# Attention block on eight cores: one exponential and one select over two PSUM banks, norms on VectorE, weights in row layout, a new order

## The diff under test

- Score pass: one `Exp` reads two neighbouring banks (128x1024), where two read one each; one causal select of GpSimd covers both. `PT` is ten pairs and no longer 21 banks. The maximum's instructions stay.
- Banks: the ring is one tensor of seven banks; `bank_plan` gives a step the bank (or neighbouring pair) that was filled longest ago. One semaphore counts all fills of TensorE, and one for each of ScalarE and VectorE counts what they have taken. A pair of the maximum is filled and freed as one.
- Norms: both halves of all eight on VectorE as (x - mean) * rstd; the step that adds epsilon is on VectorE, GpSimd does the power alone.
- Loads: all weights and x in the order in which each partition's row is contiguous; query and key weights as two loads, constants in one; modulation weights and gate rows have buffers of their own, not in `PT`. The output is written in the same row layout and put back on the host. The maxima go back in two DMAs per half, not four.
- The zero fill of the first sequence's queries moves from GpSimd to VectorE.
- The order of the steps is new throughout.

```diff
-load 0; stats1 0 0; warm 0; fill 1 0; load 4; norm1 0 0; silu; fill 0 0; stats1 0 1; xn_t 0 0; mod 0; warm 1; load 5;
-load 1; warm 2; load 7; mod_t 0; norm1 0 1; stats1 1 0; load 3; warm 3-4; proj 0 1 0; xn_t 0 1; proj 0 0 0; warm 5-6;
-proj 0 1 1; norm1 1 0; load 2; stats1 1 1; proj 0 0 1; warm 7; xn_t 1 0; fill 0 1; max 0 0; norm1 1 1; max 0 1-2;
-proj 1 1 0; stack 0 1 0; xn_t 1 1; stack 0 0 0; max 0 3; load 6; max 0 4; proj 1 0 0; load 8; fill 1 1; warm 8-9;
-stack 0 1 1; mod 1; max 0 5-7; warm 10; values 0 0; max 1 0-2; stack 0 0 1; values 0 1; max_t 0; gate; max 1 3-5;
...
+warm 0; stats1 0 0; fill 1 0; warm 1; load 0; load 4; silu; norm1 0 0; warm 2; mod 0; warm 3; stats1 0 1; mod_t 0;
+norm1 0 1; xn_t 0 0; fill 0 0; fill 1 1; load 8; warm 4; stats1 1 0; load 7; proj 0 1 0; warm 5; proj 0 0 0; xn_t 0 1;
+norm1 1 0; proj 0 0 1; load 5; xn_t 1 0; proj 0 1 1; fill 0 1; stats1 1 1; proj 1 0 0; warm 6; load 1-2; max 0 0;
+load 3; warm 7; load 6; norm1 1 1; load 11; load 10; max 0 1; stack 0 1 0; warm 8; max 0 2; proj 1 1 0; xn_t 1 1;
+mod 1; stack 0 0 0; max 0 3-5; values 0 1; max 0 6; load 9; max 0 7; values 0 0; max 1 0-1; stack 0 1 1; stack 0 0 1;
...
 def bank_plan(order):
...
+        if step[0] in PAIRED:
+            first = min(range(BANKS - 1), key=lambda w: sorted(filled_at[w:w + 2], reverse=True))
+            banks = [first, first + 1]
+        else:
+            banks = [min(range(BANKS), key=lambda w: filled_at[w])]
...
             def score(s, o, v):
-                for par in range(2):
-                    w, f = PLAN[("score", s, o, v, ("half", par))]
-                    k = 2 * (score_at[s] + SCORE_STEPS[s % 2] * o + v) + par
-                    act.wait_ge(bank_full[w], f + 1)
...
-                    if k >= PT_BANKS:
-                        act.wait_ge(pv_full, pv_before(k - PT_BANKS))
-                    fn(PT[:, k % PT_BANKS, :], W[w][:, :], ACT.Exp, scale=SCALE).then_inc(bank_taken[w], 1)
+                k = pt_pair(s, o, v)
+                act.wait_ge(filled, PLAN[("score", s, o, v)][1])
+                if k >= PT_PAIRS:
+                    act.wait_ge(pv_full, pv_before(k - PT_PAIRS))
+                fn(PT[:, k % PT_PAIRS, :, :], pair(("score", s, o, v)), ACT.Exp, scale=SCALE).then_inc(taken["act"], 1)
...
             def max_step(s, u):
...
-                    w, f = PLAN[("max", s, u, ("half", par))]
-                    dve.wait_ge(bank_full[w], f + 1)
...
+                dve.wait_ge(filled, PLAN[("max", s, u)][1])
...
-                    last.then_inc(bank_taken[w], 1)
+                last.then_inc(taken["dve"], 1)
...
+            def normalize(dst, src, m, ready):
+
+                dve.wait_ge(rstd_ready[m], 1)
+                for t in range(2):
+                    v.tensor_scalar(dst[:, t, :], src[:, t, :], mv[:, m, t, 0:1], rs[:, m, t:t + 1], ALU.subtract, ALU.mult)\
+                        .then_inc(ready, 1)
...
             def mask(s, o):
...
+                for v in range(3):
+                    pool.wait_ge(taken["act"], PLAN[("score", s, o, v)][2][1])
+                    heads = NP if v == 0 else 2
+                    part = PT[:, pt_slot(s, o, v), :, :].rearrange("p a (h q) -> p a h q", h=heads)[:, :, :, 0:P]
+                    g_.affine_select(out=part, in_=part, compare_op=ALU.is_ge, fill=0.0, base=0,
+                                     pattern=[[0, 2], [0, heads], [1, P]], channel_multiplier=-1).then_inc(masked, 1)
...
             def stats(m):
...
-                pool.wait_ge(ln_step[m], 2)
-                g_.tensor_scalar(nw[:, m, :], mv[:, m, :, 1], EPS, None, ALU.add).then_inc(ln_step[m], 1)
-                g_.tensor_scalar(nm[:, m, :], mv[:, m, :, 0], -1.0, None, ALU.mult)
                 pool.wait_ge(ln_step[m], 3)
-                g_.tensor_tensor(rs[:, m, :], nw[:, m, :], powers[:, :], ALU.pow).then_inc(ln_step[m], 1)
-                pool.wait_ge(ln_step[m], 4)
-                g_.tensor_tensor(nm[:, m, :], nm[:, m, :], rs[:, m, :], ALU.mult).then_inc(rstd_ready[m], 1)
+                g_.tensor_tensor(rs[:, m, :], nw[:, m, :], powers[:, :], ALU.pow).then_inc(rstd_ready[m], 1)
```

More of the change, by code:

```diff
@@ L87, in schedule, with adaln_attention_channel_mix_kernel @@
     return order
+TAKEN_BY = {"mod": "dve", "mod_t": "dve", "gate": "act", "xn_t": "act", "proj": "dve", "values": "act", "max": "dve",
+            "max_t": "dve", "score": "act", "head_t": "dve", "attn_t": "act", "out_proj": "dve", "xn2_t": "act", "key": "act",
+            "rec": "act", "value": "dve"}
+PAIRED = ("max", "score")
 def bank_plan(order):
-    takes = {"mod": 1, "mod_t": 1, "gate": 1, "xn_t": 1, "proj": 1, "values": 1, "max": 2, "max_t": 1, "score": 2, "head_t": 1,
-             "attn_t": 1, "out_proj": 1, "xn2_t": 1, "key": 1, "rec": 1, "value": 1}
-    plan, n = {}, 0
+    plan, fills, takes = {}, 0, {"act": 0, "dve": 0}
+    filled_at = [w - BANKS for w in range(BANKS)]
+    held, seen = {}, {"act": 0, "dve": 0}
     for step in order:
-        for k in range(takes.get(step[0], 0)):
-            plan[step + (("half", k),) if takes[step[0]] == 2 else step] = (n % BANKS, n // BANKS)
-            n += 1
+        if step[0] not in TAKEN_BY:
+            continue
+        if step[0] in PAIRED:
[3 more added lines that the diff above has]
+            banks = [min(range(BANKS), key=lambda w: filled_at[w])]
+        by = TAKEN_BY[step[0]]
+        fills += 1
+        for w in banks:
+            filled_at[w] = fills
+        takes[by] += 1
+        freed = {}
+        for w in banks:
+            if w in held:
+                was, at = held[w]
+                if at > seen[was]:
+                    freed[was] = seen[was] = at
+            held[w] = (by, takes[by])
+        plan[step] = (banks, fills, (by, takes[by]), freed)
     return plan
-def adaln_attention_channel_mix_kernel(nc, x, qk_w, v_w, o_w, r_w, k_w, c_w, mu, cond, mod_w, out):
+def adaln_attention_channel_mix_kernel(nc, x, q_w, k_w, v_w, late_w, small, mod1_w, mod2_w, out):
     f32, f32r, bf16 = mybir.dt.float32, mybir.dt.float32r, mybir.dt.bfloat16
@@ L121, in sem @@
             return ctx.enter_context(nc.semaphore(name))
[L124 to L128, removed]
+        qk_sb = sb("qk_sb", [P, 2, EC, E])
+        v_sb = sb("v_sb", [P, EC, E])
+        late_sb = sb("late_sb", [P, 4, EC, E])
+        o_sb, r_sb, k_sb, c_sb = (late_sb[:, n, :, :] for n in range(4))
+        gated_w = sb("gated_w", [P, 2, B, EC, E])
+        mod1_sb = sb("mod1_sb", [P, EC, 2 * E])
+        small_sb = sb("small_sb", [P, 2 * EC + EC * B])
         gate_sb = sb("gate_sb", [P, B, 2 * E])
@@ L131, in adaln_attention_channel_mix_kernel @@
         mod_rows = sb("mod_rows", [P, 2, P])
-        cond_sb, th_sb = (sb(n, [P, EC, B]) for n in ("cond_sb", "th_sb"))
+        th_sb = sb("th_sb", [P, EC, B])
         sT = sb("sT", [P, EC, QUARTER])
@@ L254, in squares @@
         def squares(e, eng, s):
-            w, f = PLAN[("key", s)]
-            e.wait_ge(bank_taken[w], f + 1)
+            by, n = PLAN[("key", s)][2]
+            e.wait_ge(taken[by], n)
             eng.tensor_tensor(ka, ka, ka, ALU.mult).then_inc(squared, 1)
[L260 to L275, removed]
         @block.sync
         def _(sp):
-            def rows(name):
-                return name.rearrange("(c p) f -> p c f", p=P)
             def load(what):
@@ new lines, in stack @@
+                sp.wait_ge(hi_ready, proj_at[("proj", b, which, j)] + 1)
+                for k in ((0, 1), (0, 2))[which]:
+                    sp.dma_start(dst[k:P:4, :, at].bitcast(f32), pieces[:, s % 2, which, 0, :, :])\
+                        .then_inc(stack_loaded[s][which], 16)
+                by, n = PLAN[("proj", b, which, j)][2]
+                sp.wait_ge(taken[by], n)
+                k = (2, 1)[which]
+                sp.dma_start(dst[k:P:4, :, at].bitcast(f32), pieces[:, s % 2, which, 1, :, :])\
+                    .then_inc(stack_loaded[s][which], 16)
@@ L443, in max_step @@
                             pe.wait_ge(stack_loaded[n][which], STACK)
-                banks = pair_of_banks(("max", s, u))
+                free_bank(("max", s, u))
+                banks = PLAN[("max", s, u)][0]
                 n, qb = (u, 0) if j == 0 else (u // 2, 2 + u % 2)
@@ L449, in max_step @@
                         rows = slice(ROWS * par, ROWS * (par + 1))
-                        last = mm(W[banks[par]][:, at:at + w], Qs[b][rows, n, q * P:(q + 1) * P], Ks[b][rows, n, 0:w],
+                        last = mm(ring[:, banks[par], at:at + w], Qs[b][rows, n, q * P:(q + 1) * P], Ks[b][rows, n, 0:w],
                                   start=True, stop=True)
-                        if at + w == parts[-1][1] + parts[-1][2]:
-                            last.then_inc(bank_full[banks[par]], 1)
+                last.then_inc(filled, 1)
             def max_t(s):
-                bankt, full = free_bank(("max_t", s))
-                w, f = PLAN[("max", s, MAX_STEPS[s % 2] - 1, ("half", 1))]
```

(61 more changed lines are left out.)

451 lines of the change are left out of this document (196 added, 255 removed).

## The computation

```python
mod = (silu(c) @ wmod).reshape(16, 6, 1, 256)            # sa, ca, ga, sb, cb, gb
ga, gb = (2 * (g >= 0) - 1) * maximum(abs(g), 0.25)      # each of the two gates
h = layernorm(x) * (1 + ca) + sa                         # x: 16 x 512 x 256, f32
q, k, v = h @ in_proj_weight.T                           # 16 heads of 16
attn = softmax(where(causal, q @ k.T / 4, -inf)) @ v
x = x + ga * (attn @ out_proj_weight.T)
h = layernorm(x) * (1 + cb) + sb
h_prev = h shifted by one token (zeros first)
xr, xk = mu * h + (1 - mu) * h_prev                      # a mu of its own for each
x = x + gb * sigmoid(xr @ W_r) * (square(relu(xk @ W_k)) @ W_v)
```

## The kernel as it stood

| | |
|---|---|
| time, median of 3 runs | 151.39 us (150.67 to 152.49) |
| the profiled execution: span of its slowest core | 148.6 us |
| spans of the eight cores in it | 144.7 to 148.6 us |
| busy: TensorE, VectorE, ScalarE, GpSimd | 126.6, 98.4, 82.4, 59.0 us |
| matmuls of the maximum pass, first start | 26.0 us |
| granted TensorE clock, slowest core | 0.989 of full speed |

### Profiler output for the unedited kernel

How to read it: one execution, slowest core, us unless ns; L and a number is a source line. 1 busy time by engine, 2 the same in 40 slices (tenths; PEclk the granted TensorE clock), 3 DMA queues, 4 the chain that set the end, 5 groups by cost and what they waited for, 6 DMA issues and landing times.

```text
span 148.6 us, 3295 instructions; the slowest of 8 cores (144.7 to 148.6 us)
## 1 busy us (share of the span) xinstructions
PE 126.6 (85%) x1080; PEld 90.4 (61%) x1080; DVE 98.4 (66%) x360; ACT 82.4 (55%) x150; POOL 59.0 (40%) x120
## 2 busy tenths in 40 slices
PE   1138998997699996987989999999999998997990
PEld 0023786875456563756646665668886867875860
DVE  0593035899459999699998996747144049378722
ACT  7804247659031694238956867873999954405130
POOL 5669201910006174003845029940726650134210
PEclk9999999999879999999999999999999999999999
DMA  3980057797000399319300000000000002000222
GB/s 79 187 279 20 0 192 232 177 351 253 4 0 13 73 344 329 107 28 278 131 7 0 9 4 0 0 7 7 0 2 7 0 4 71 0 0 0 75 71 71
DMA packets 11744, 12.67 MB, mean 85 GB/s; under 512 B 1096, under 2 KB 10704, under 8 KB 11728
## 3 DMA queue, kind: packets, MB, share of 16 engines
q1 hardware_dynamic: 11728, 12.46, 27.6%
HBM read 4.98 MB, written 1.05 MB: 41 GB/s over the span
## 4 chain that ended last, share of the span: by engine, by line
PE 50%; DMA 12%; DVE 11%; SPq 8%; issue 7%; ACT 6%; POOL 3%; ACTq 0%; DVEq 0%
PE ring L522 15%; PE pv_bank L497 9%; DMA Qs<-post_area 8%; PE ring L475 8%; SPq L269 5%; PE ring L450 5%; PE ring L419 4%; PE ring L546 3%; DVE post_area L855 3%; ACT PT L641 3%; DVE norm_area L751 2%; PE ring L506 2%; DMA xin<-x 2%; DVE masked_out L791 2%; SPq L317 1%
## 5 line engine op out<-in xcount | busy, mean ns | idle before, releaser
L791 DVE CUSTOM_DVE_ANT_0 masked_out<-ring,maskf 128x128 f32<-128x128 f32 (+3 forms) x128 | 54.4, 486 | 5.8 <-PE ring L450 5.5
L641 ACT ACTIVATE PT<-ring 128x512 f32<-128x512 f32 x80 | 41.1, 630 | 7.8 <-PE ring L475 7.7
L942 POOL TENSOR_SCALAR_AFFINE_SELECT PT<-PT 128x256 f32<-128x256 f32 (+1 forms) x48 | 21.7, 481 | 24.9 <-ACT PT L641 24.8
L450 PE MATMUL ring<-Ks,Qs 64*128 64x256 f32 (+3 forms) x128 | 19.1, 366 | 5.2 <-DMA Qs<-post_area 4.1
L497 PE MATMUL pv_bank<-PT,Va 128*32 128x256 f32 (+1 forms) x384 | 20.0, 347 | 0.0
L475 PE MATMUL ring<-Qs,Ks 64*128 64x256 f32 (+1 forms) x192 | 17.8, 297 | 2.0 <-ACT PT L641 1.1
L419 PE MATMUL ring<-hT,qk_sb 128*128 128x256 f32 x64 | 17.4, 422 | 0.6 <-ACT hT L597 0.6
L475 PEld LDWEIGHTS ring<-Qs,Ks 64*128 64x128 f32 x192 | 13.2, 185 | 7.3 <-issue 3.7
L450 PEld LDWEIGHTS ring<-Ks,Qs 64*128 64x128 f32 x128 | 10.4, 184 | 10.7 <-issue 6.8
L497 PEld LDWEIGHTS pv_bank<-PT,Va 128*32 128x32 f32 x384 | 11.4, 109 | 8.3 <-issue 2.7
L419 PEld LDWEIGHTS ring<-hT,qk_sb 128*128 128x128 f32 x64 | 13.0, 212 | 4.0 <-ACT hT L597 1.5
(11 more groups left out here) (78 smaller groups left out, 183.3 us busy)
## 6 DMA issues: line engine op xcount, KB each, us to landing
Ks<-post_area SPq DMA_DIRECT2D x12, 256.0 KB, 3.5
Qs<-post_area SPq DMA_DIRECT2D x12, 256.0 KB, 3.9
xin<-x SPq DMA_DIRECT2D x4, 256.0 KB, 8.0
PT<-mod_w SPq DMA_DIRECT2D x1, 1024.0 KB, 8.3
out<-post_area SPq DMA_DIRECT2D x4, 256.0 KB, 2.2
PT<-mod_w SPq DMA_DIRECT2D x1, 512.0 KB, 7.3
qk_sb<-qk_w SPq DMA_DIRECT2D x1, 512.0 KB, 8.3
gate_sb<-gate_rows SPq DMA_DIRECT2D x2, 256.0 KB, 3.6
```

The lines of the kernel that those rows point to most:

```text
L450: last = mm(W[banks[par]][:, at:at + w], Qs[b][rows, n, q * P:(q + 1) * P], Ks[b][rows, n, 0:w], start=True, stop=True)
L641: fn(PT[:, k % PT_BANKS, :], W[w][:, :], ACT.Exp, scale=SCALE).then_inc(bank_taken[w], 1)
L791: last = v.tensor_tensor_reduce(out=masked_out[:, par, at:at + size], in0=W[w][:, at:at + size], in1=maskf[:, T - size:T], scale=1.0, scal ...
L942: g_.affine_select(out=part, in_=part, compare_op=ALU.is_ge, fill=0.0, base=0, pattern=[[0, NP if v == 0 else 2], [1, P]], channel_multipl ...
```

## Timing with the edit

The kernel now needs 6.8% more time.

The changed kernel takes 162.14 us (median of 5 runs) where the kernel before takes 151.53 us beside it: a ratio of 1.068, with a 95% interval of 1.060 to 1.076. The change makes the kernel slower by 10.6 us. The ratio goes by the fast executions alone, at 160.62 to 162.29 us; two of the five, 170.48 us and the median itself, are counted as slow ones, in which some cores show a lower clock. In the profiled execution the spans of its eight cores are 154.9 to 158.6 us where they were 144.7 to 148.6.

A forecast was written before the change was run, and what follows sets the result against it. It took early transfers, then VectorE's maximum pass, then a nearly full TensorE as bounds. From 151.4: exponentials -1, transfers -4.5, norms -1, VectorE's added work +2, order -1 gives 145.9, taken as 145.5 us; range 140.5 to 150.

The forecast's parts named there:

- the 54.4 us of maxima: Maximum pass: VectorE works through 54.4 us of maxima and keeps the 4 to 5 us lead from earlier transfers.
- The early transfers: Early part: a query restacking transfer of 8.28 us falls to about 4, the half behind starts earlier; 4.5 us won.
- VectorE's added work: VectorE takes over ScalarE's norms and a zero fill of the first queries; 2 us charged in the maximum pass.
- the new order's own term: Step order throughout: the new order may close about 1 us more.
- The last norm: Last stage: two small GpSimd steps leave, 0.6 us with handovers; with the same at the head about 1 us together.
- The exponentials: Score pass: forty over two banks drop forty fixed starts, 3 to 6 us of ScalarE time, perhaps 1 at the end.
- the 1 us at the end: Share of the exponentials' ScalarE saving that perhaps reaches the end through waits between score and weights: 1 us.
- The strongest way to the other side: Delayed first restacking, VectorE's norms and fill, TensorE waiting for bank pairs: 153.5 us; slower by over 1% given 0.08.

## Looking back

### Why the prediction was wrong

The prediction was 145.5 us, in a range of 140.5 to 150; measured are 162.14 us. The time moved the other way.

**The main cause of the slowdown is a wait of VectorE for its own last instruction, which the prediction did not price.** The change frees a pair of banks as one and merged the waits that protect the scratch of the maxima: each step waits for the whole step before it. VectorE, which is the limit in the first halves of the maximum pass, then starts a step 0.22 to 0.23 us after the start of the last accumulator read of the step before, where it used to start with that read. In the trace 30 of 47 steps start so. With this wait alone put back to the older form (each half waits for the same half of the previous step), the changed kernel took 154.50 us and not 162.14: 7.6 of the 10.6 us. The same wait put alone into the kernel before made it 1.6% slower (0.4 to 2.9%), some 2.4 us, with as many gaps (30). The prediction read the diff's line on the maximum as "the instructions stay", and took the 54.4 us of maxima as a sum that would only be shifted. The instructions did stay (487 ns each, 486 before); what changed is how they follow each other. Neither count nor length of instructions shows that; the wait's distance does. This is the step that failed: the pass was taken as a sum of unchanged instructions with no new wait between them, and this wait, put at nothing, cost 7.6 us.

A part of that seems to have come through TensorE. Between 41 and 61 us the granted clock of the slowest core was 0.83 with the merged wait and 1.00 with the older one, and a projection of eight matmuls in that stretch took 3.47 us and not 1.99. On cores whose clock stayed at 1.00 over the whole program the span fell by 4.6 us (155.3 and 154.9 to 150.7 and 150.3) when the older wait was put back, so the gaps alone are worth that much. That the gaps are what lowers the clock on the other cores is not shown: three of eight cores had 1.00 in that stretch with the gaps there.

**The early transfers (4.5 us to be won) were right in their mechanism, but the win was spent.** The prediction said that a restacking transfer of 8.28 us would shrink and the half behind it start earlier. It did: the transfers of those queries took 7.0 to 8.3 us from issue to landing before, and 3.2 to 3.9 after. After the change no maximum waits for a stack: the second half's maxima begin right behind the first half's, at 42.2 us. But the waits between the halves of the pass, which the transfers made in part, were only 3.4 us in all and are 0.4 now, so 4.5 us was more than there was to win. And in the kernel before the second half began at 39.0 us. The first maximum came 3.9 us later (30.5 us and not 26.6), and the steps of the first half took 1.2 us more. What failed here is the start of the pass, which was taken as unmoved. It was not the transfers that moved it: the last one of the first maximum's queries was issued at 21.62 us, 1.2 us earlier than before, and landed within 3.0 us. The new order puts three projections that the first maximum doesn't need ahead of it on TensorE, one more than before, two of them behind a norm that came late, and TensorE reached the first maximum at 29.30 us where it had been at 25.96.

**VectorE's added work (norms and a zero fill) was charged 2 us inside the maximum pass, and its place was not looked at.** VectorE's busy time rose by 13.4 us (98.4 to 111.8). Inside the pass the charge was about right: in the fourth half VectorE has 4.9 us of work other than maxima, and had 2.3, and with the older wait put back that half lasts 25.1 to 26.8 us where it lasted 23.2. Nothing was charged for the head. There the zero fill takes VectorE from 13.75 to 17.88 us, in front of the statistics of the next norm. That next norm then took 3.68 us beside GpSimd's zero fill of 3.62 us, where undisturbed norms of this form took 0.73. The Trainium skill, "SBUF — State Buffer", section "Who interferes with whom", says that VectorE and GpSimd share a pair of ports as an exclusive lock, and that a `tensor_scalar` can enter the mode that takes it. These traces agree: whichever norm of VectorE met a fill was stretched to about the fill's end (3.68, 3.18 and 3.17 us), and the same norms took 0.73 us where the fill stood elsewhere; maxima, which read PSUM, ran beside a fill at their usual length (0.42 us for 256 columns). The kernel before had one such meeting, 3.67 us at 6.28 us, at one of the two instructions of its first norm; ScalarE made the other seven instructions of the first norms, and two of them beside a fill took 1.09 us together, no longer than without one (1.08). So the change moved the long meeting from the first norm to the third.

How much of the late start reaches the end is open, and the new order's own term, 1 us to be won, shows nowhere: with the older wait put back the first maximum still starts 3.5 us later than before. With both fills on GpSimd and clear of the later norms, and with the older wait, the kernel took 154.99 us, no better than the 154.50 with the older wait alone. About 3 us (1.8%, 0.9 to 2.7%) stay between the kernel with the older wait alone and the one before; its pass begins at 30.1 us and lasts 69.9, so the lag stands already at the first maximum (3.5 us). In the trace TensorE's order in the head makes the late first maximum; what an edit of that order alone would give was not measured, and neither was the worth of the load order, the norms on VectorE, or banks that are filled and freed in pairs.

**The last norm was to save 0.6 us and saved nothing.** From the aggregation of the moments to the first transpose it took 2.59 us before (132.56 to 135.15) and 2.74 after (142.05 to 144.79). Two small steps of GpSimd did go. But VectorE makes both halves in a row, and they took 1.59 us (143.38 to 144.97), beside an addition on GpSimd that began at 143.24 us and took 1.26; before, ScalarE's half took 0.60 with VectorE's half of 0.41 beside it.

**The exponentials were sized wrongly, and the term was small.** The prediction estimated 3 to 6 us of ScalarE time from the mean of 630 ns against a union of 41.1 us, and 1 us at the end. The union of the forty double ones is 39.6 us, so it fell by 1.5 us. Instructions of ScalarE in a row overlap: in the kernel before two exponentials over one bank take 1.09 us together and four take 2.06, and in the changed kernel one over two banks takes 1.03. The Trainium skill, "ScalarE: Activation LUTs", section "What ACT_TABLE_LOAD costs", gives 186 ns and 0.833 ns for each element, with an overlap of about 93 ns in a row. By that page a pair of single ones would take some 1.13 us and a double one 1.04, as an estimate; the traces agree with it within 0.04 us. With the older wait, splitting each double exponential into two took 156.57 us and not 154.50, with intervals that overlap (1.7 to 5.4% and 0.9 to 2.7% above the kernel before), so the 1 us at the end is neither shown nor refuted.

The strongest way to the other side named a first restacking delayed by 3 us, 4 us of norms and fill on VectorE, and TensorE waiting for banks, of which there are only three pairs, at 153.5 us. The norms and the fill were there; the first transfers were issued over 1 us earlier. Its price covers none of the wait. That the kernel with the older wait lands near it, at 154.5 us, confirms none of its terms.

### What to carry to other kernels

When semaphores are merged, ask of every wait how far back in its own engine's order the awaited instruction lies: a wait for the instruction just issued costs a start each time, here 0.22 us at 30 of 47 steps, and a wait for the one before that cost nothing here. A second half, or a second scratch, keeps that distance. Before moving work to VectorE, lay its timeline beside GpSimd's: a norm of 0.7 us that meets a fill of 3.6 us waits the fill out. And a fixed start that is hidden behind its predecessor can't be saved: take back-to-back pieces from the trace, not the mean of one.

### What the runs showed of the hardware that was not expected

- A maximum of VectorE that waits for nothing recent starts with the accumulator read of its predecessor (42.95 us both). One that waits for its predecessor starts 0.22 to 0.23 us after that start, in both kernels (41.69 and 41.92 us in the one before with the wait put in). The Trainium skill, "VectorE: DVE Perf Modes", section "The DRAIN you can't avoid", says of a row of `tensor_copy` that a semaphore after each costs nothing extra. These maxima have a wait for the instruction just ahead, and for them the 0.22 us measured decides.
- A fill of GpSimd, which reads no SBUF, stretches a norm of VectorE, two `tensor_scalar`, from 0.73 to as much as 5.19 us, where 1.84 us of other fills preceded its 3.63. ScalarE's norms beside a fill keep their length (1.09 us for two, and 1.08 without).
- With the older wait in place, taking a fill off VectorE made the kernel 3.7 us slower (154.50 to 158.20), because the other fill, moved along with it, then met a norm in the middle of the maxima. TensorE idled 1.42 us for it, and its clock was 0.50 from 35 to 41 us. With that fill moved behind the norm the time was 154.99 us.
